# Latent attention with 32 heads: the query of the next head made behind the small entry, and handed over in two halves of 512 columns

**Trace summary.** How to read it: one execution, slowest core, us unless ns; L and a number is a source line. 1 busy time by engine, 2 the same in 40 slices (tenths; PEclk the granted TensorE clock), 3 DMA queues, 4 the chain that set the end, 5 groups by cost and what they waited for, 6 DMA issues and landing times.

```text
span 1471.2 us, 35638 instructions
## 1 busy us (share of the span) xinstructions
PE 1241.6 (84%) x12848; PEld 760.2 (52%) x12848; DVE 1083.6 (74%) x1826; ACT 986.5 (67%) x1901; POOL 778.5 (53%) x408
## 2 busy tenths in 40 slices
PE   6797887888888887999986788888888888799996
PEld 4344554555555554444553455555555555544553
DVE  6548888888888888245577788888888888724555
ACT  6438888888998998011125889988998999701111
POOL 2108999996777774011112777767676767301111
PEclk9759999999999999999998999999999999899999
DMA  8459988888887889500100798888888788850000
GB/s 280 147 174 192 162 185 160 184 174 162 158 163 153 163 155 154 184 1 15 71 22 15 137 157 163 162 157 159 160 156 163 153 163 155 151 177 1 15 14 29
DMA packets 631411, 196.62 MB, mean 134 GB/s; under 512 B 612800, under 2 KB 618048, under 8 KB 630464
## 3 DMA queue, kind: packets, MB, share of 16 engines
q1 hardware_dynamic: 631360, 195.94, 64.0%
HBM read 37.36 MB, written 7.50 MB: 30 GB/s over the span
## 4 chain that ended last, share of the span: by engine, by line
issue 35%; POOL 22%; DVE 16%; ACT 12%; PE 10%; SPq 3%; DMA 1%; DVEq 0%; POOLq 0%; ACTq 0%
DVE nmax L948 7%; ACT ps L714 6%; POOL work L506 5%; POOL work L504 5%; POOL work L508 4%; ACT work L721 4%; POOL work L510 3%; DVE big L988 2%; DVE work L1004 2%; PE ps L1222 2%; PE ps L1218 1%; PE ps L1256 1%; SPq L383 1%; SPq L380 1%; DVE work L968 1%
## 5 line engine op out<-in xcount | busy, mean ns | idle before, releaser
L1004 DVE SCALAR_TENSOR_TENSOR work<-ps,work 128x1024 f16<-128x1024 f32 (+1 forms) x320 | 356.2, 1113 | 100.7 <-ACT work L721 98.4
L714 ACT ACTIVATE ps<-ps,nmax 128x512 f32<-128x512 f32 (+7 forms) x512 | 365.1, 714 | 70.5 <-DVE nmax L948 67.9
L948 DVE TENSOR_REDUCE nmax<-ps 128x1 f32<-128x512 f32 (+7 forms) x512 | 367.0, 748 | 40.7 <-PE ps L1260 40.2
L1256 PE MATMUL ps<-akT,work 128*128 128x512 f16 (+3 forms) x768 | 253.3, 330 | 89.3 <-POOL work L510 56.9
L721 ACT ACTIVATE work<-ps 128x1024 f16<-128x1024 f32 (+1 forms) x320 | 300.4, 939 | 37.5 <-ACT ps L714 3.0
L1300 PE MATMUL ps<-lat,work 128*128 128x64 f16 x2304 | 237.6, 194 | 62.8 <-DVE big L988 50.3
L503 POOL TENSOR_TENSOR work<-work,sin_d 64x1024 f32<-64x1024 f32 x62 | 145.9, 2353 | 261.9 <-DVE work L968 173.5
L1300 PEld LDWEIGHTS ps<-lat,work 128*128 128x128 f16 x2304 | 209.4, 98 | 95.6 <-issue 78.5
L1259 PE MATMUL ps<-akT,work 128*128 128x512 f16 (+3 forms) x768 | 252.0, 328 | 0.0
L1260 PE MATMUL ps<-akT,work 128*128 128x512 f16 (+3 forms) x768 | 251.7, 328 | 0.0
L1302 PE MATMUL ps<-lat,work 128*128 128x64 f16 x2304 | 237.9, 194 | 0.0
(11 more groups left out here) (157 smaller groups left out, 2101.8 us busy)
## 6 DMA issues: line engine op xcount, KB each, us to landing
work<-work SPq DMA_TRANSPOSE x640, 3.2
big<-in_x SPq DMA_DIRECT2D x4, 1024.0 KB, 6.6
big<-in_wot SPq DMA_DIRECT2D x8, 512.0 KB, 4.4
work<-in_wot SPq DMA_DIRECT2D x8, 512.0 KB, 5.1
work<-in_x SPq DMA_DIRECT2D x8, 512.0 KB, 5.2
work<-split_weights SPq DMA_DIRECT2D x2, 2048.0 KB, 14.2
out<-work SPq DMA_DIRECT2D x8, 512.0 KB, 2.8
work<-split_weights SPq DMA_DIRECT2D x2, 1184.0 KB, 8.2
```

The lines of the kernel that those rows point to most:

```text
L714: ins = act.activation(scores_of(e)[:, lo:hi], scores_of(e)[:, lo:hi], ACT.Exp, bias=nmax[:, k:k + 1], accum_out=rsum[:, a, i:i + 1])
L948: ins = dve.tensor_reduce(nmax[:, k:k + 1], scores_of(e)[:, lo:hi], AX_X, ALU.max, negate=True)
L1004: dve.scalar_tensor_tensor(out=parts[j][:, cols:2 * cols], in0=scores_of(e)[:, 0:cols], scalar=PSCALE, in1=parts[j][:, 0:cols], op0=ALU.mu ...
L1256: pe.matmul(out, qh[a][:, at], akT_h[:, 2, keys], start=True, stop=False)
```

**Starting point.**

| what | value |
|---|---|
| time, median of 3 | 1479.07 us (1475.93 to 1479.52) |
| the profiled execution: its time, its span | 1473.07 us, 1471.2 us |
| busy: TensorE, VectorE, ScalarE, GpSimd | 1241.6, 1083.6, 986.5, 778.5 us |
| from 118 to 590 us (pairs of the first batch): VectorE, ScalarE, GpSimd | 402.12, 416.56, 376.53 of 472 us |
| from 860 to 1270 us (pairs of the second batch): the same | 352.91, 369.43, 304.00 of 410 us |
| L1256, first product of scores: idle before it on TensorE | 89.3 us, of them 56.9 for L510 of GpSimd |
| L682 (copy, 128x1024), L688 (exchange, 32x1024), L968 (the same on VectorE) | 1018, 1053, 686 ns |
| L721, for 128x1024 and for 128x512 | 1024, 597 ns |

**Reference program.**

```python
q = _rms_norm(x @ wq_a.T, q_norm_w) @ wq_b.T          # 128 plain + 64 rotated columns a head
q_pe = _apply_rope(q_pe, cos[None, :, None, :], sin[None, :, None, :])
kv_up = _rms_norm(kv_c, kv_norm_w) @ wkv_b.T
...
scores = (jnp.einsum('bshd,bthd->bhst', q_nope, k_nope) + jnp.einsum('bshd,btd->bhst', q_pe, k_pe)) * scale
scores = jnp.where(causal[None, None], scores, jnp.finfo(scores.dtype).min)
probs = jax.nn.softmax(scores, axis=-1)
out = jnp.einsum('bhst,bthd->bshd', probs, v).reshape(b, s, NH * V_DIM)
return out @ wo.T
```

**Change tried.** The query entry stands second in each head, behind the small entry (3), and makes the query of the head that follows at once. Its product, copy, exchanges, rotation and split run in two halves of 512 positions with semaphores of their own. The high and low parts of a half lie side by side in the same bytes that hold the half before its split. TensorE waits for the first half at a head's first entry and for the second half at its entry (7). The normalisation, the inversion and one transpose of the sums are placed anew, and only one query is made ahead of the pairs, not two.

```diff
-ENTRIES = [x for a in range(2) for x in [("S", a, tiles) for tiles in TILES] + [("Q", a, ())]]
+ENTRIES = [x for a in range(2) for x in [("S", a, TILES[0]), ("Q", 1 - a, ())] + [("S", a, tiles) for tiles in TILES[1:]]]
 NE = len(ENTRIES)
 NS = NE - 2
-HEAD_START, HEAD_END = (0, NE // 2), (NE // 2 - 2, NE - 2)
-Q_SLOT = (NE // 2 - 1, NE - 1)
+HEAD_START, HEAD_END = (0, NE // 2), (NE // 2 - 1, NE - 1)
+Q_SLOT = (1, NE // 2 + 1)
 SLOTS = 3
 LAG = 5
-INVERT_AT, NORM_AT = (9, 2), (10, 3)
-SUMS_AT = {"pe": (6, 9), "act": (6, 8), "dve": (7, 9)}
-FIRST_BANK = (0, 6)
+INVERT_AT, NORM_AT = (10, 4), (11, 5)
+SUMS_AT = {"pe": (6, 8), "act": (6, 8), "dve": (7, 9)}
+FIRST_BANK = 0
...
-    qh, ql = zip(*(carve(x.bitcast(F16), SEQ, SEQ) for x in qv))
+    def query_part(a, part, cols):
+
+        c = cols.start // BANK
+        at = (2 * c + part) * BANK - c * BANK
+        return qv[a].bitcast(F16)[:, at + cols.start:at + cols.stop]
...
+    def head_of_query(b, p, e):
+
+        return head_no(b, p, 1) if e == Q_SLOT[0] else head_no(b, p + 1, 0)
+
+    def half(c):
+
+        return slice(c * BANK, (c + 1) * BANK)
...
             rows = slice(ROPE, P)
-            pool.wait_ge(q_ready, n)
-            pool.wait_ge(q_swapped, n + 1)
-            pool.wait_ge(q_swapped_dve, n - b)
-            pool.tensor_tensor(qv[a][rows, :], qv[a][rows, :], sin_d[rows, :], ALU.mult)
-            pool.tensor_tensor(qf[rows, :], qf[rows, :], cos_d[rows, :], ALU.mult).then_inc(q_step, 1)
-            pool.wait_ge(q_step, n * 3 + (1 - 3 * (b + 1)))
-            pool.tensor_tensor(qf[rows, :], qf[rows, :], qv[a][rows, :], ALU.add).then_inc(q_step, 1)
-            pool.wait_ge(q_step, n * 3 + (2 - 3 * (b + 1)))
-            pool.tensor_tensor(qh[a][:, :], qf[:, :], one.broadcast_to([P, SEQ]), ALU.mult).then_inc(q_step, 1)
-            pool.wait_ge(q_step, n * 3 + (3 - 3 * (b + 1)))
-            pool.tensor_tensor(ql[a][:, :], qf[:, :], qh[a][:, :], ALU.subtract).then_inc(q_ready, 1)
+            for c in range(2):
+                cols, step = half(c), 3 * c - 6 * (b + 1)
+                pool.wait_ge(q_ready[1 - c], n + c)
+                pool.wait_ge(q_swapped[c], n + 1)
+                pool.wait_ge(q_swapped_dve[c], n - b)
+                pool.tensor_tensor(qv[a][rows, cols], qv[a][rows, cols], sin_d[rows, cols], ALU.mult)
+                pool.tensor_tensor(qf[rows, cols], qf[rows, cols], cos_d[rows, cols], ALU.mult).then_inc(q_step, 1)
+                pool.wait_ge(q_step, n * 6 + (step + 1))
+                pool.tensor_tensor(qf[rows, cols], qf[rows, cols], qv[a][rows, cols], ALU.add).then_inc(q_step, 1)
+                pool.wait_ge(q_step, n * 6 + (step + 2))
+                pool.tensor_tensor(query_part(a, 0, cols), qf[:, cols], one.broadcast_to([P, BANK]), ALU.mult).then_inc(q_step, 1)
+                pool.wait_ge(q_step, n * 6 + (step + 3))
+                pool.tensor_tensor(query_part(a, 1, cols), qf[:, cols], query_part(a, 0, cols), ALU.subtract).then_inc(q_ready[c], 1)
...
-            act.wait_ge(query_filled, n + 1)
-            act.wait_ge(q_ready, n)
-            act.activation(qf.rearrange("p (h s) -> p h s", h=2), ps[:, bank:bank + 2, :], ACT.Copy,
-                           scale=1.0 / WSCALE).then_inc(q_copied, 1)
+            for c in range(2):
+                act.wait_ge(query_filled[c], n + 1)
+                act.wait_ge(q_ready[c], n)
+                act.activation(qf[:, half(c)], ps[:, bank + c, :], ACT.Copy, scale=1.0 / WSCALE).then_inc(q_copied[c], 1)
 
         def exchange(n, a):
 
-            act.wait_ge(q_copied, n + 1)
-            act.activation(qv[a][LOW_HALF, :], qf[HIGH_HALF, :], ACT.Copy).then_inc(q_swapped, 1)
+            for c in range(2):
+                act.wait_ge(q_copied[c], n + 1)
+                act.activation(qv[a][LOW_HALF, half(c)], qf[HIGH_HALF, half(c)], ACT.Copy).then_inc(q_swapped[c], 1)
...
-                if not last:
-                    query(head_no(b, p + 1, a), 2 * (e % SLOTS))
-                    exchange(head_no(b, p + 1, a), a)
+                if not (last and e == Q_SLOT[1]):
+                    query(head_of_query(b, p, e), 2 * (e % SLOTS))
+                    exchange(head_of_query(b, p, e), a)
...
-                if first and e == 0:
-                    query(b * NH + 1, FIRST_BANK[1])
-                    exchange(b * NH + 1, 1)
...
-            dve.wait_ge(q_copied, n + 1)
-            dve.tensor_copy(qv[a][HIGH_HALF, :], qf[LOW_HALF, :]).then_inc(q_swapped_dve, 1)
+            for c in range(2):
+                dve.wait_ge(q_copied[c], n + 1)
+                dve.tensor_copy(qv[a][HIGH_HALF, half(c)], qf[LOW_HALF, half(c)]).then_inc(q_swapped_dve[c], 1)
...
+                if e == NORM_AT[1] and not first:
+                    normalise(b, p - 1, 1)
+                if e == NORM_AT[0]:
+                    normalise(b, p, 0)
                 largest(b, p, e)
-                if e == 0 and not first:
-                    exchange(head_no(b, p, 1), 1)
-                if e == 1 and first:
-                    exchange(head_no(b, p, 1), 1)
-                if e - 1 == Q_SLOT[0] and not last:
-                    exchange(head_no(b, p + 1, 0), 0)
                 if e:
                     low_part(b, p, e - 1)
+                elif not first:
+                    low_part(b, p - 1, NE - 1)
+                if e in Q_SLOT and not (last and e == Q_SLOT[1]):
+                    exchange(head_of_query(b, p, e), ENTRIES[e][1])
                 if e == INVERT_AT[1] and not first:
                     invert(b, p - 1, 1)
-                if e == NORM_AT[1] and not first:
-                    normalise(b, p - 1, 1)
                 if e == INVERT_AT[0]:
                     invert(b, p, 0)
-                if e == NORM_AT[0]:
-                    normalise(b, p, 0)
...
-                    pe.wait_ge(q_copied, head_no(b, of + 1, ENTRIES[before][1]) + 1)
+                elif not (last and before == Q_SLOT[1]):
+                    for c in range(2):
+                        pe.wait_ge(q_copied[c], head_of_query(b, of, before) + 1)
             elif e == 0:
-                pe.wait_ge(q_copied, b * NH + 1)
+                for c in range(2):
+                    pe.wait_ge(q_copied[c], b * NH + 1)
             elif b == 0:
                 pe.wait_ge(fold_lo, FOLDS)
             if kind == "Q":
-                query(p * 2 + (2 + a), 2 * (e % SLOTS))
+                query(p * 2 + 1 if e == Q_SLOT[0] else p * 2 + 2, 2 * (e % SLOTS))
                 return
-            if e == HEAD_START[a] and not early:
-                pe.wait_ge(q_ready, p * 2 + (a + b * NH + 1))
+            if e == HEAD_START[a]:
+                pe.wait_ge(q_ready[0], head_no(b, p, a) + 1)
+            if e == HEAD_START[a] + 2:
+                pe.wait_ge(q_ready[1], head_no(b, p, a) + 1)
             for i, start, end in tiles_of(e):
-                if early:
-                    pe.wait_ge(*((half_ready, b + 1) if i >= NT // 2 else (q_ready, b * NH + 1)))
...
-        def query(h, bank, half_filled=None):
+        def query(h, bank):
 
             w0h, w0l, w1 = (x[:, ds(h * P, P)] for x in (wq0h, wq0l, wq1))
-            for c in (1, 0):
-                cols = slice(c * BANK, (c + 1) * BANK)
-                terms = ((w0h, akT_h[:, 0, cols]), (w0l, akT_h[:, 0, cols]), (w0h, akT_l[:, 0, cols]),
-                         (w1, akT_h[:, 1, cols]), (w1, akT_l[:, 1, cols]))
+            for c in range(2):
+                terms = ((w0h, akT_h[:, 0, half(c)]), (w0l, akT_h[:, 0, half(c)]), (w0h, akT_l[:, 0, half(c)]),
+                         (w1, akT_h[:, 1, half(c)]), (w1, akT_l[:, 1, half(c)]))
                 for n, (x, y) in enumerate(terms):
                     ins = pe.matmul(ps[:, bank + c, :], x, y, start=(n == 0), stop=(n == len(terms) - 1))
-                if c and half_filled is not None:
-                    ins.then_inc(half_filled, 1)
-            ins.then_inc(query_filled, 1)
+                ins.then_inc(query_filled[c], 1)
...
-                weigh_now = e in Q_SLOT
-                if weigh_now:
+                at_query = e in Q_SLOT
+                if not at_query:
+                    issue(b, p, e, first, last)
+                if e >= LAG:
                     weigh(b, p, first, e - LAG)
-                issue(b, p, e, first, last)
-                if e >= LAG and not weigh_now:
-                    weigh(b, p, first, e - LAG)
-                elif not first and not weigh_now:
+                elif not first:
                     weigh(b, p - 1, False, e - LAG + NE)
+                if at_query:
+                    issue(b, p, e, first, last)
...
-            query(0, FIRST_BANK[0], half_filled)
-            query(1, FIRST_BANK[1])
+            query(0, FIRST_BANK)
```

(86 more changed lines are left out.)

**Predicted.** The prediction took GpSimd as full during weight splits and ScalarE as the nearest limit elsewhere. From 1479 us it took off 23 us for heads without splits and added 12 us for the halves: 1468 us, range 1448 to 1488.

**Outcome.** Run time went up by 3.4%.

The changed kernel takes 1527.21 us (median of 4, 1526.66 to 1530.5), the kernel before beside it 1477.5 us (1473.9 to 1479.52). The ratio is 1.0344, 95% interval 1.0316 to 1.0371: slower by about 50 us, and outside the forecast range.

What follows compares the result with a forecast made beforehand.

Steps and rivals of the forecast that it cites:

- the sum's first term: Heads without weight splits: ScalarE loses most of its wait; some 51 heads save 0.45 us each, 23 us.
- The price of the halves: GpSimd's five operations pay about 0.19 us each; in the stretch with weight splits eleven heads lose 12 us.
- The strongest way to the slow side: ScalarE's copy of the second half waits for GpSimd's previous rotation: 14.8 to 15.1 us a head, about 1496 us.

**Why the prediction was wrong.**

**The main cause.** The change did more than move and halve the query: it also changed what VectorE does ahead of two maxima, and that cost more than the rest could bring. The normalisation of every head now stands, with the inversion, ahead of the maxima of entry (4, 2). The low part of the sums, with ScalarE's copy of them, now stands ahead of the maxima of entry (7). ScalarE, the engine nearest its limit, waits for these maxima: 122.8 us in all against 67.9 us before. With the normalisation put behind the maxima the changed kernel took 1492.6 us, with the sums handled one slot later 1499.7 us, and with both (called the mended kernel below) 1468.7 us, against 1527.2 us as changed. The last is level with the kernel before (ratio 1.0024, 0.9982 to 1.0065), though the query stays in its new place and in halves; ScalarE's wait for the maxima is then 45.0 us. The order counts in the kernel before as well: the low part of the sums put ahead of the maxima of (7) there cost 46 us, most of it because VectorE then also waited 1.71 us a pair for ScalarE's copy.

**The step that failed** is the sum's first term: that ScalarE loses most of its wait and a head falls to about 14.4 us, which would save 23 us. It took ScalarE's wait as a consequence of the query alone and left out the order of VectorE's work around the maxima. Heads without weight splits went from 14.86 us to 15.75 us: 46 of them took 38 us more where 0.45 us each was to be won. Part of this order stands in the diff as changed lines (the normalisation), the rest in a line whose numbers for VectorE and ScalarE did not change: the sums keep slot 7 on VectorE, while the query entry pushes entry (7) from slot 7 to slot 8.

**A part of that term came true.** TensorE's wait for GpSimd at a head's scores went, from 56.9 us to none in the profile of the changed kernel. With VectorE's order mended a head took 14.5 us, near the forecast 14.4 us. The small instructions added on ScalarE cost about 0.15 us a head (copy and exchange 2.25 us from start to end, 2.10 us before), less than the 0.25 us forecast. In the kernel before, one normalisation put behind the maxima brought nothing (1470.4 us against 1471.2 us): a wait of 0.34 us for the maxima turned into one of 0.43 us at entry (7), which stood behind the whole rotation on GpSimd. So the new place with the halves seems to lift a limit, which is argued from these waits; how much of the 0.36 us a head is its own and how much is the better order was not separated. That the mended kernel took just the forecast 1468 us is luck in part: the kernel before ran at 1471 us beside it, not at the 1479 us from which the sum starts.

**The price of the halves was right.** The forecast had the rotation grow from 11.3 to 12.4 us and a head with a weight split from 15.3 to 16.4 us, 12 us in all. Measured were 12.5 us, 16.4 to 16.5 us and 11.7 us over twelve heads. In the changed kernel itself no engine shows a wait for GpSimd in these heads. With VectorE's order mended they still took 16.5 us each, and TensorE's scores then waited 10.0 us for GpSimd between 200 and 320 us; so that length comes from the full GpSimd and would have stood without the bad order too. Three of the five operations take 1.27 us for what took 2.35 us, and the two others 1.04 for 1.89 us and 1.16 for 2.13 us: 0.18 to 0.19 us for each extra instruction. The Trainium skill (GPSIMD Engine Reference, section 3.1) gives about 2.6 cycles for an element of an operation with two inputs; at the 1.2 GHz it uses, an estimate from that page is 1.11 us for 512 columns and 2.22 us for 1024. This trace shows 1.27 and 2.35 us, so a nearly constant 0.13 to 0.16 us stands on top, and the second half pays it again. These heads are also why the mended kernel is no faster than the old one: in its profile they take 11 us more than before, and the other heads 16 us less.

**The strongest way to the slow side named the right direction by a wrong road.** It had all engines wait for GpSimd's previous rotation, 14.8 to 15.1 us a head and 1496 us. In the changed kernel neither TensorE's scores nor ScalarE's copy of the query shows a wait for GpSimd. That road does exist without the halves: with the query whole in its new place a head took about 19 to 21 us and the kernel 1790.6 us, since the small entry's scores, the product of the next query (3.4 us in the turn followed, 2.3 us in the changed kernel), copy, exchange and the rotation of 11.3 us then form one ring. The section "Optimizing Scalar/DVE Operations" of the Trainium skill (Perfetto Trace Analysis) says of ScalarE and VectorE that, where they are not saturated but cause bubbles on other engines, breaking up instructions may let work finish sooner. The 263 us between the whole and the halved query agree with it, though here GpSimd's rotation was broken up together with the copy and the exchanges; the 11.7 us are what the halves cost where GpSimd is full.

**What to carry to other kernels.**

When one engine feeds another in small steps, read the order of every side task around the producing instruction. In the kernel before, 0.7 us of VectorE work, put ahead of a maximum that ScalarE waits for, cost 46 us over 31 pairs, since it brought a wait of 1.71 us for another engine with it; behind the maximum it stood in no one's way. A diff that moves a large thing for a good reason may lose by the small things around it, so each line of the schedule deserves its own term. That holds for lines that stay as they are, too, where slots are numbered and the moved thing shifts them. And look for stretches where the engine that gets extra instructions is already full; there their price goes into the time one to one.

**What was not expected of the hardware.**

- The query whole in its new place cost a further 263 us. TensorE then waits 283.5 us for GpSimd at its scores, and the granted clock is 0.86 of full speed over the profiled run, against 0.96 in the changed kernel. From 425 to 428 us, after TensorE had waited 4.19 us, the granted clock was 0.50 of full speed, the lower of its two levels (1.2 GHz of 2.4); from 429 us it was 1.00 again. The ten products of the query that took 2.3 us in the changed kernel took 3.4 us there, so the idle time cost some TensorE time on top.
- The two edits of VectorE's order give back almost the same together as singly: pairs of 31.51 us lost 1.49 us and 1.13 us, and 2.50 us with both.
- VectorE's exchange of the query in two halves takes 0.75 to 0.91 us where GpSimd pauses for it, and 0.95 to 1.97 us between 200 and 262 us, where GpSimd works almost without a gap. The whole exchange of the kernel before took 0.69 us, and 0.69 to 1.02 us in that stretch. No run here shows the reason, and this length is no term of the sums above.
